# Half of the packing of edge keys moved into the first stage of a two-layer transformer kernel

## What was changed

Of the eight segments of 128 edges that a partition has in each chunk, the first four are now made into keys and packed in `qkv_stage`, by VectorE, in pieces set between the operations of each token chunk. Their keys and the packed candidates are stored to memory; `expert_stage` loads all packed candidates once, copies 96 of them per chunk beside the 96 that it still makes, and goes on as before. The arithmetic is the same.

```diff
+EARLY = SEGS // 2             # 4 of 8 segments
+EARLY_COLS = EARLY * SEG      # 512
+LATE_COLS = CC - EARLY_COLS   # 512
...
 qkv_stage, sync:
+            def load_edges(n):
+                if n >= 2:
+                    sp.wait_ge(keyed, n)
+                sp.dma_start(edge[:, n % 2], e_v[:, :, n * CC:n * CC + EARLY_COLS]).then_inc(edges_loaded[n % 2], 16)
+            def store_keys(n):
+                sp.wait_ge(packed, n + 2)
+                sp.dma_start(keys_dram[:, n * CC:n * CC + EARLY_COLS], kb[:, n % 2]).then_inc(keys_stored[n % 2], 16)
+                sp.dma_start(packed_dram[:, n], cand[:, n % 2].rearrange("p s k -> p (s k)")).then_inc(keys_stored[n % 2], 16)
...
             store_k(NCH - 1)
+            store_keys(NCH - 1)
             for part in range(2):
                 sp.dma_start(qk_dram[0, part, :, 0:CH], ...).then_inc(landed["q_first_stored"], 16)
             sp.wait_ge(k_stored, 64 * NCH + 1)
             load_k(NCH - 1)
+            for b in range(2):
+                sp.wait_ge(keys_stored[b], 16 * NCH + 1)
...
 qkv_stage, vector:
+            def edge_keys(n, b, i):
+                dve.wait_ge(edges_loaded[b], 16 * i + 16 + 1)
+                dve.tensor_scalar(sp1[:], edge[:, b, 0], 4095, 1, ALU.min, ALU.add).then_inc(packing, 1)
+                ...
+                dve.scalar_tensor_tensor(kk[:], edge[:, b, 1], 4096.0, sp1[:], ALU.mult, ALU.add).then_inc(packing, 1)
+            def inner_keys(n, b, i):
+                ...
+                dve.scalar_tensor_tensor(kb[:, b], edge[:, b, 1], 4096.0, kk[:], ALU.is_lt, ALU.mult).then_inc(keyed, 1)
+                ...
+            def largest(n, b, r):
+                ...
+                for g in range(EARLY):
+                    ins = dve.max(cand[:, b, g, 8 * r:8 * r + 8], rest[:, g * SEG:(g + 1) * SEG])
+                ...
+            def remove(n, b, r):
+                ...
+                for g in range(EARLY):
+                    dve.match_replace(work[:, part], cand[:, b, g, 8 * r:8 * r + 8], rest[:, part], 0.0).then_inc(packing, 1)

                     centre(n + 1, 1 - b)
+                edge_keys(n, b, i)
                 rnorm(n, b, 0)
                 rnorm(n, b, 1)
+                inner_keys(n, b, i)
                 unit(n, 0)
+                largest(n, b, 0)
                 if following:
                     invert(n + 1, 1 - b)
                 unit(n, 1)
+                remove(n, b, 0)
                 low(n, b, 0)
                 rnorm(n, b, 2)
+                largest(n, b, 1)
                 low(n, b, 1)
                 rnorm(n, b, 3)
                 unit(n, 2)
+                remove(n, b, 1)
                 unit(n, 3)
                 low(n, b, 2)
+                largest(n, b, 2)
                 low(n, b, 3)
...
 expert_stage:
+            sp.dma_start(early[:], packed_dram).then_inc(early_loaded, 16)      # ahead of the experts' weights
...
+                then(dve.tensor_copy(cand[:, 0:EARLY].rearrange("p s k -> p (s k)"),
+                                     early[:, bass.ds(n, 1)].rearrange("p a k -> p (a k)")))
...                                                                 # the three key operations on 512 columns, not 1024
-                    for g in range(SEGS):
-                        then(dve.max(cand[:, g, 8 * r:8 * r + 8], rest[:, g * SEG:(g + 1) * SEG]))
+                    for g in range(LATE):
+                        then(dve.max(cand[:, EARLY + g, 8 * r:8 * r + 8], rest[:, g * SEG:(g + 1) * SEG]))
...                                                                 # match_replace likewise
```

More of the change, by code:

```diff
@@ L23 @@
 QS, KS = 16.0, 1024.0
+EDGES = 1048576
+EC = EDGES // P
+BITS = 12
+CC = EC // NCH
+SEG = 128
+KEEP = 24
+PART = 16
+SEGS = CC // SEG
+KEPT = SEGS * KEEP
+EARLY = SEGS // 2
+EARLY_COLS = EARLY * SEG
+LATE_COLS = CC - EARLY_COLS
 class Memory:
@@ L78, in _, with qkv_stage @@
                                pattern=[[-1, P]], channel_multiplier=1).then_inc(filled, 1)
-def qkv_stage(nc, x, wqkvT, temp, qk_dram, v_sb, kst, landed, ones_mean, block_ones, ident):
+def qkv_stage(nc, passed, x, wqkvT, temp, edges, qk_dram, keys_dram, packed_dram, v_sb, kst, landed, ones_mean, block_ones, ident):
     x_v = x.rearrange("(k p) n -> p k n", p=P)
     w_v = wqkvT.rearrange("(k p) o -> p k o", p=P)
+    e_v = edges.rearrange("t (p c) -> p t c", p=P)
     TILES = CH // P
@@ L111, in qkv_stage @@
         kparts = m.sb("k_parts", [P, 2, 2, 2, CH], F16)
+        edge = m.sb("edge_ends", [P, 2, 2, EARLY_COLS], I32)
+        sp1 = m.sb("src_plus_1", [P, EARLY_COLS])
+        kk = m.sb("key_any", [P, EARLY_COLS])
+        kb = m.sb("key_half", [P, 2, EARLY_COLS])
+        work = m.sb("key_left", [P, EARLY_COLS])
+        cand = m.sb("key_packed", [P, 2, EARLY, KEEP])
         mean_ps = m.ps("mean_ps", [P, CH])
@@ L131, in qkv_stage @@
         v_ready, v_copied, k_stored = m.sem("v_ready"), m.sem("v_copied"), m.sem("k_stored")
+        edges_loaded = [m.sem("edges_loaded0"), m.sem("edges_loaded1")]
+        keys_stored = [m.sem("keys_stored0"), m.sem("keys_stored1")]
+        packing, keyed, packed = m.sem("packing"), m.sem("keyed"), m.sem("packed")
         block = s.enter_context(nc.Block())
@@ L161, in store_k @@
                     load_k(n - 1)
+            def load_edges(n):
[6 more added lines that the diff above has]
+                sp.dma_start(packed_dram[:, n], cand[:, n % 2].rearrange("p s k -> p (s k)")).then_inc(keys_stored[n % 2], 16)
             for n in range(2):
                 load_x(n)
+                load_edges(n)
             for n in range(NCH):
@@ L170, in _ @@
                     store_k(n - 1)
+                    store_keys(n - 1)
+                    if n + 1 < NCH:
+                        load_edges(n + 1)
             store_k(NCH - 1)
+            store_keys(NCH - 1)
             for part in range(2):
@@ L406, in low, with chunk @@
                     .then_inc(low_ready, 1)
-            def chunk(n, b, following):
+            PACKING = 2 + 4 * EARLY
+            def edge_keys(n, b, i):
+                dve.wait_ge(edges_loaded[b], 16 * i + 16 + 1)
+                dve.tensor_scalar(sp1[:], edge[:, b, 0], 4095, 1, ALU.min, ALU.add).then_inc(packing, 1)
+                dve.wait_ge(packing, PACKING * n + 1 + 1)
+                dve.wait_ge(keyed, n + 1)
+                dve.scalar_tensor_tensor(kk[:], edge[:, b, 1], 4096.0, sp1[:], ALU.mult, ALU.add).then_inc(packing, 1)
+            def inner_keys(n, b, i):
+                dve.wait_ge(packing, PACKING * n + 2 + 1)
+                dve.wait_ge(keys_stored[b], 32 * i + 1)
+                dve.scalar_tensor_tensor(kb[:, b], edge[:, b, 1], 4096.0, kk[:], ALU.is_lt, ALU.mult).then_inc(keyed, 1)
+                dve.wait_ge(keyed, n + 2)
+                dve.sem_inc(passed, 1)
+            def largest(n, b, r):
+                rest = kb[:, b] if r == 0 else work[:]
+                if r:
+                    dve.wait_ge(packing, PACKING * n + 2 + 2 * r * EARLY + 1)
+                    dve.sem_inc(passed, 1)
+                for g in range(EARLY):
+                    ins = dve.max(cand[:, b, g, 8 * r:8 * r + 8], rest[:, g * SEG:(g + 1) * SEG])
+                    if r < KEEP // 8 - 1:
+                        ins.then_inc(packing, 1)
+                if r == KEEP // 8 - 1:
+                    ins.then_inc(packed, 1)
+            def remove(n, b, r):
+                rest = kb[:, b] if r == 0 else work[:]
+                dve.wait_ge(packing, PACKING * n + 2 + (2 * r + 1) * EARLY + 1)
+                dve.wait_ge(packed, n + 1)
+                dve.sem_inc(passed, 1)
+                for g in range(EARLY):
+                    part = slice(g * SEG, (g + 1) * SEG)
+                    dve.match_replace(work[:, part], cand[:, b, g, 8 * r:8 * r + 8], rest[:, part], 0.0).then_inc(packing, 1)
+            def chunk(n, b, i, following):
                 if following:
@@ L436, in _ @@
                 for b in range(2):
-                    chunk(2 * i + b, b, True)
+                    chunk(2 * i + b, b, i, True)
             for b in range(2):
-                chunk(NCH - 2 + b, b, b == 0)
+                chunk(NCH - 2 + b, b, NCH // 2 - 1, b == 0)
 def attention_stage(nc, temp, qk_dram, v_sb, kst, landed, res, attn, ident):
@@ L941, in _ @@
             dve.tensor_copy(top_w[:], w_ps[:]).then_inc(step, 1)
[L944 to L952, removed]
 LISTED = 64
@@ L1053, in close, with expert_stage @@
         mm.then_inc(self.closed, 1)
-def expert_stage(nc, passed, a, xn, top_w, top_i, keys_dram, plan, counts):
+def expert_stage(nc, passed, a, xn, top_w, top_i, keys_dram, packed_dram, plan, counts):
     F = 512
@@ L1078, in expert_stage @@
         y_ps = m.ps("y_ps", [P, 2, KC, CH])
[L1080 to L1084, removed]
+        raw = m.sb("raw", [P, 2, 2, LATE_COLS], I32)
+        sp1 = m.sb("src_plus_1", [P, LATE_COLS])
+        kk = m.sb("key_any", [P, LATE_COLS])
```

(22 more changed lines are left out.)

## The computation

```python
# layer 0
x = x + _L0_conv_ref(_ln_c(x), w_qkv, w_proj, temperature)   # attention, 8 heads of 32
t = _to_tokens(x)
t = t + _L0_ffn_ref(_ln_t(t), Wr, ..., gamma, beta)          # router, 2 of 8 experts, LayerNorm
...
# layer 0 attention
qkv = einsum('oc,bcs->bos', w_qkv, xf)
q = _l2norm(q); k = _l2norm(k)
attn = softmax(einsum('bhsd,bhtd->bhst', q, k) * temperature)
...
# layer 1 ffn, graph attention over the edges
src = concatenate([edge_index[0], loops]); dst = concatenate([edge_index[1], loops])
e = leaky_relu(a_src[src] + a_dst[dst])
alpha = exp(e - e_max[dst]) / denom[dst]                     # softmax per target
agg = segment_sum(h[src] * alpha, dst)
```

## The kernel as it stood

| what | before |
| --- | --- |
| median of three runs | 2826.51 us |
| the profiled execution, its own time | 2817.49 us |
| its span | 2815.6 us |
| mean granted TensorE clock | 0.945 |
| PE busy | 2517.6 us, 89% |
| DVE busy | 1873.1 us, 67% |
| ACT busy | 1410.6 us, 50% |
| POOL busy | 263.9 us, 9% |

### Its profile

The page is one execution under the profiler, slowest core; times in us unless marked ns, Lnnn a source line. Parts: engine busy times, 40 slices in busy tenths (PEclk is TensorE's granted clock), DMA queues, the critical chain, the costliest instruction groups (busy, mean ns, idle before and its releaser), DMA issues. The chain is left out here.

```text
span 2815.6 us, 38771 instructions
## 1 busy us (share of the span) xinstructions
PE 2517.6 (89%) x14444; PEld 1227.8 (44%) x14444; DVE 1873.1 (67%) x3073; ACT 1410.6 (50%) x1575; POOL 263.9 (9%) x248
## 2 busy tenths in 40 slices
PE   6995999999999999999885999787764997999998
PEld 4662222222222222222252555464542775666666
DVE  3664888888888888888646999464643664434663
ACT  2444999999999999999501111103300221223211
POOL 2220000000000000000020000031023212522000
PEclk9897999999999999999987999898976999999999
DMA  1113000000010000000103110000021000100000
GB/s 56 45 52 112 9 8 8 9 8 9 23 53 9 9 8 9 8 8 1 64 0 106 45 45 15 1 1 5 1 69 9 4 2 4 4 2 3 8 23 30
DMA packets 55105, 62.40 MB, mean 22 GB/s; under 512 B 19234, under 2 KB 45090, under 8 KB 54434
## 3 DMA queue, kind: packets, MB, share of 16 engines
q1 hardware_dynamic: 50594, 59.23, 6.6%
q0 software_dynamic: 4352, 1.06, 0.9%
HBM read 42.99 MB, written 17.27 MB: 21 GB/s over the span
## 5 line engine op out<-in xcount | busy, mean ns | idle before, releaser
L607 ACT ACTIVATE program_residual<-attention_s_ps,attention_neg_bound 128x1024 f32<-128x1024 f32 x684 | 712.9, 1117 | 37.2 <-PE attention_s_ps L525 20.6
L525 PE MATMUL attention_s_ps<-attention_q_stack,k_stacks 128*128 128x512 f16 x2048 | 521.2, 383 | 32.4 <-DMA attention_q_stack<-qk_scratch 24.0
L525 PEld LDWEIGHTS attention_s_ps<-attention_q_stack,k_stacks 128*128 128x128 f16 x2048 | 158.6, 98 | 515.1 <-ACT program_residual L607 242.6
L607 ACT ACTIVATE attention_probs<-attention_s_ps,attention_neg_bound 128x1024 f32<-128x1024 f32 x340 | 357.0, 1117 | 18.0 <-PE attention_s_ps L525 9.6
L537 PE MATMUL attention_o_ps<-program_residual,v_all 128*32 128x512 f32 x2736 | 328.9, 598 | 0.0
L631 DVE TENSOR_TENSOR attention_quad_sums<-attention_half_sums 128x1024 f32<-128x1024 f32 x256 | 313.6, 1225 | 8.8
L624 DVE TENSOR_TENSOR attention_half_sums<-program_residual 128x1024 f32<-128x1024 f32 x172 | 204.4, 1220 | 50.6 <-ACT program_residual L607 50.6
L624 DVE TENSOR_TENSOR attention_half_sums<-attention_probs,program_residual 128x1024 f32<-128x1024 f32 x172 | 204.4, 1219 | 42.9 <-ACT program_residual L607 42.9
L624 DVE TENSOR_TENSOR attention_half_sums<-program_residual,attention_probs 128x1024 f32<-128x1024 f32 x168 | 199.6, 1219 | 42.2 <-ACT attention_probs L607 42.2
L537 PE MATMUL attention_o_ps<-attention_probs,v_all 128*32 128x512 f32 x1360 | 163.5, 598 | 0.0
L2545 PE MATMUL dense_hidden_ps<-graph_normed,experts_w_sb 128*128 128x512 f32 x320 | 153.6, 605 | 9.3 <-ACT dense_hidden L2571 8.0
(11 more groups left out here) (447 smaller groups left out, 3317.2 us busy)
## 6 DMA issues: line engine op xcount, KB each, us to landing
k_stacks<-qk_scratch SPq DMA_DIRECT2D x64, 128.0 KB, 2.9
attention_q_stack<-qk_scratch SPq DMA_DIRECT2D x64, 128.0 KB, 2.9
expert_raw<-in_edges SPq DMA_DIRECT2D x16, 512.0 KB, 5.0
qkv_x_in<-in_x SPq DMA_DIRECT2D x8, 512.0 KB, 4.5
qk_scratch<-qkv_k_parts SPq DMA_DIRECT2D x32, 128.0 KB, 2.0
program_residual<-in_x SPq DMA_DIRECT2D x1, 4096.0 KB, 12.9
keys_scratch<-expert_key_chunk SPq DMA_DIRECT2D x8, 512.0 KB, 3.0
experts_w_sb<-in_ew SPq DMA_DIRECT2D x2, 2048.0 KB, 11.6
```

Source lines behind the costliest of these rows:

```text
L525: mm = nc.tensor.matmul(s_ps[:, n % AHEAD, i], kst[:, j, t * P:(t + 1) * P], qst[:, G % 2, j], start=True, stop=True)
L607: nc.scalar.activation(slot(n), s_ps[:, n % AHEAD], ACT.Exp, bias=nbias[:, h:h + 1], scale=1.0 / (QS * KS)).then_inc(exp_done, 1)
```

## Measured

About level: a run takes 0.49% more time than it did.

The changed kernel takes 2839.65 us (median of 16 runs, 2826.32 to 2860.32), the kernel before 2828.55 us on the same occasion (16 runs, 2814.17 to 2842.78). The ratio is 1.0049 with a 95% interval of 1.0030 to 1.0068 (it is taken over all runs and is not the quotient of the two medians, 1.0039): about 14 us slower, a small loss, and clear of noise. The profiled execution took 2836.01 us, span 2834.2 us, mean granted clock 0.942.

A forecast was written before the change was run, and what follows sets the result against it. It took TensorE as nearly full in both stages, waiting for VectorE in order in the first. From 2826.5 us, less 8 gained, plus about 12 lost, it summed to about 2830 us and gave 2829 us, range 2808 to 2848.

The forecast's parts named there:

- the verdict: Whole kernel: no measurable change, with chances of 0.85 for within 1%, 0.08 for faster and 0.07 for slower.
- The size of the work: VectorE's packing of half a chunk: maxima, replacements and key operations, about 6.8 us, or 55 us over eight chunks.
- Little of VectorE's saved time lies on the path: Middle of expert stage: TensorE busy 39.58 of 40 us, VectorE 36.2, so relieving VectorE gains little.
- the rival that the stage followed VectorE: Expert stage follows VectorE, first-stage gaps take all pieces: 3 us gained a chunk, 2800 us; faster by over 1%: 0.08.
- The size of the gain: Expert stage: 4 to 6 us in the first chunk, less 1 to 2 for the added load, plus later chunks; 8 us.
- the 1 us for each later chunk: Expert stage, each chunk after the first: a gain of up to 1 us.
- The third unit is late and the fourth spread waits 1.5 us: First stage: first replacement and second maxima move the third unit by 2.1 us; fourth spread starts 1.5 us late, 8 x 1.5.
- The keys fit the gap of 2.92 us ahead of the first norm: First stage, VectorE: key operations, about 0.6 us each on 512 columns, fit the 2.92 us gap ahead of the first norm.
- The clock: No term in the prediction; it only noted TensorE busy 39.58 of 40 us at full clock in mid expert stage.

## Review

### Why the prediction was nearly right on the whole and wrong in several steps

The main cause: packing half of the keys between VectorE's operations of the first stage made that stage 18.9 us longer in the profile, and the expert stage, from which the work was taken, gave back 4.7 us, since TensorE sets its pace. In two other kernels with the same added work, one with the expert stage as before and one with two pieces moved, the first stage was 14 to 15 us longer. With the added work and the expert stage as before the kernel took 1.0086 times the time before (1.0051 to 1.0121); with both parts 1.0049 (1.0030 to 1.0068). With the added transfers and the relieved expert stage, but no packing in the first stage, it took 0.9995 (0.9967 to 1.0024).

**The range held, the verdict did not.** I gave 2829 us, 2808 to 2848, and no measurable change; measured were 2839.65 us and a ratio whose interval leaves out 1. Within 1% was right. The sum was 12 us lost less 8 us gained. The profile shows 18.9 us lost in the stage and 1.6 us more behind it, where TensorE waits for q from memory, and 4.7 us gained. Both terms missed in the same direction, and a range of 20 us to either side took that in; the mechanism did not earn it.

**The size of the work: right, by two errors.** I put half of a chunk's packing at 6.8 us of VectorE. Its busy time in the stage rose from 126.2 to 181.1 us, 6.9 us a chunk. The three key operations took 2.5 us and not 1.6, while a removal with its value load took 0.26 us from start to start and not 0.34.

**Little of VectorE's saved time lies on the path: right.** VectorE's busy time in 40 us in the middle of the expert stage fell from 36.2 to 29.7 us, TensorE's stayed at 39.58, and VectorE took to waiting 35.6 us for TensorE. This holds against the rival that the stage followed VectorE and would gain 3 us a chunk.

**The size of the gain: about half of it.** I summed 4 to 6 us for the first chunk, less 1 to 2 for the added load, and up to 1 us in each later chunk, 8 in all. TensorE's wait for the first one-hot rows fell by 6.5 us; less 0.6 us for the load and some slow matmuls, that is the 4.7 us of the whole stage. The later chunks gave nothing (269.5 us before and 270.2 us after, from the first real count to the end). The term that failed is the 1 us for each later chunk.

**The third unit is late and the fourth spread waits 1.5 us: right pieces, wrong place and size.** I blamed the first removal and the second maxima, which stand between the second unit and the third, and put the whole cost on the fourth spread. After the change the fourth spread waited 0.2 to 0.45 us for the unit in some chunks only. TensorE waited instead one step earlier, 0.6 us at the third spread, for norms that VectorE spreads by channel behind the same pieces: 5.4 us at both spreads over seven chunks, where I had 1.5 us in each. The first spread waited 0.2 to 0.5 us (1.9 us in all), the end of the last chunk cost 2.6 us more than before, and the waits for ScalarE's norms fell by 2.2 us, so that all waits rose by 7.8 us. With the two pieces left out, 4.9 of 8.2 us of added waits went, and 0.6 of the 2.0 us that the added work costs a chunk. With the two moved ahead of the second unit, the waits stayed (26.7 us) and the period went only from 27.93 to 27.72 us. In the changed kernel that place had 2.0 us of idle time or more in the first three chunks only; 2 us of idle time stood a little earlier in each chunk and were not tried. So the two pieces are the largest single part of the waits, but not the whole cost, and whether a better place would have saved it is not shown. Each chunk holds chains from TensorE through ScalarE and VectorE back to TensorE, in fixed orders, and a piece that ends late in a gap delays one of them.

**The keys fit the gap of 2.92 us ahead of the first norm: by themselves, not with the other pieces.** With the three key operations alone, and the other packing left out, the second key operation took 0.69 us and VectorE still idled 1.7 to 2.2 us ahead of the first norm, in all chunks but the last. In the changed kernel the second removal and the third maxima stand ahead of the keys, which so came beside GpSimd's squares: the second key operation took 1.41 to 1.55 us in six of eight chunks, and the norm operation behind it up to 1.59 us (0.82 before). The third key operation, of the same form and with GpSimd idle, took 0.68 us. The gap was used up, and the first spread came 0.2 to 0.5 us late.

**The clock: a term that was missing.** I priced all at the clock of the rows. The same matmuls took 11.1 us more of TensorE's time in the changed kernel's profile, with a granted clock of 0.86 in the stage and not 0.90. The Trainium skill (TensorE: Matmul & The Clock Gate, Terms) puts the penalty of the slow state at its time times one less the share of pulses passed, so half of it; the trace agrees, with 3.76 us for four products in it and 1.88 us out of it. The 11.1 us fall into two parts. In six chunks from the first to the seventh TensorE was busy 142.8 us before and 150.0 us after. It was busy 150.3 us with the expert stage as before, 149.4 us with the two pieces moved and 149.2 us with them left out, 147.7 us with the keys left out, but 144.6 us with the keys alone and 144.4 us with the transfers alone. There is one profile of each, yet they order by the work added to VectorE, so most of these 7 us come with it. They do not follow the waits: leaving out the two pieces took away 4.9 us of waits and 1.1 us of busy time in the six chunks. By what path the work slows TensorE is open. Ahead of the six chunks the same products took 33.1 us in the changed kernel, 27.3 us with the expert stage as before, whose first stage is the same program, and 27.4 us before, so that these 5.7 us came by chance. Behind the six chunks the changed kernel was 1.8 us less busy than before. The added waits repeat: 25.7, 26.1 and 26.7 us in the three kernels with all the added work, against 17.9 and 17.5 us before and with the transfers alone.

### What to carry to other kernels

Work moved off an engine gains only what the other engine was seen to wait for it: here one wait of 10.9 us at the start of a stage, and nothing in seven further chunks in which both engines had looked nearly equally full. Idle time of an engine in a tightly ordered pipeline is not free room: 7 us of pieces in 10 us of gaps cost 2 us a chunk at both orders that were tried, 0.8 to 0.9 us of it in waits and the rest in slower matmuls. A gap has to be read in every chunk: one that was 4.6 us long in one chunk was 0.07 us long in the next. For each piece, ask which engine's next wait ends right behind the gap, and leave some tenths of a microsecond there.

### What the runs showed of the hardware

VectorE and GpSimd slow each other. Groups of the changed kernel in the first stage, the two key operations of one form, and then GpSimd's square (30 to 260 us):

```profile
L455 DVE SCALAR_TENSOR_TENSOR qkv_key_any<-qkv_edge_ends,qkv_src_plus 128x512 f32<-128x512 int32 x8 | 10.3, 1282 | 0.3
...
L460 DVE SCALAR_TENSOR_TENSOR qkv_key_half<-qkv_edge_ends,qkv_key_any 128x512 f32<-128x512 int32 x8 | 5.4, 679 | 0.0
```

```profile
L322 POOL TENSOR_TENSOR qkv_x_squared<-qkv_x_centred 128x1024 f32<-128x1024 f32 x7 | 15.9, 2274 | 0.0
```

The square took 1894 ns on average before, 1893 ns with the keys left out, and 1890 ns with the keys alone, where they mostly end before it starts (the first of the two then took 797 ns on average). One chunk of the changed kernel in time, VectorE and then GpSimd:

```profile
156.95 1.54 DVE L455 SCALAR_TENSOR_TENSOR qkv_key_any<-qkv_edge_ends,qkv_src_plus 128x512 f32<-128x512 int32 x1
159.00 1.27 DVE L424 TENSOR_TENSOR qkv_qk_norm_floored<-qkv_qk_norm,qkv_least_norm 128x16 f32<-128x16 f32 x1 [0.51 <-ACT qkv_qk_norm L354]
```

```profile
156.90 1.04 POOL L327 TENSOR_TENSOR qkv_qk_squared<-qkv_qk_raw 128x512 f32<-128x512 f32 x1 [3.59 <-ACT qkv_qk_raw L376]
157.90 2.34 POOL L322 TENSOR_TENSOR qkv_x_squared<-qkv_x_centred 128x1024 f32<-128x1024 f32 x1
```

The key operation is issued 0.05 us behind a square of 1.04 us and ends 0.55 us behind that square's end, most of its own length of 0.69 us; the second square then takes 2.34 us and not 1.89, and the small norm operation, 0.17 us when alone, ends with it. In these rows they take turns. The Trainium skill (SBUF — State Buffer, Who interferes with whom) says that a VectorE instruction with two inputs in the buffer contends with a GpSimd instruction that reads it, and that the later one blocks; the trace agrees. A gap on VectorE beside a GpSimd operation is shorter than it looks.
